# Moving the fourth query tile's normalisation into its own slot in two self attentions, with a signal for each transpose

### Which function is being tuned?

```python
q, k, v = split_heads(x @ Wq), split_heads(x @ Wk), split_heads(x @ Wv)
q, k = _apply_rope(q, cos, sin), _apply_rope(k, cos, sin)   # first layer only
scores = jnp.einsum('bhqd,bhkd->bhqk', q, k) / np.sqrt(128)
scores = jnp.where(causal, NEG_INF, scores)
attn = softmax(scores, axis=-1)
ctx = jnp.einsum('bhqk,bhkd->bhqd', attn, v)
x = _layernorm(x + ctx.reshape(b, s, 2048) @ Wo)
```

### What was edited?

In the self attentions the fourth tile's reciprocal, high half and remainder are computed in the fourth slot of the same unit, after its exponent, and no longer in the first slot of the next unit. On VectorE they come ahead of the V remainder (L1078) and the head's output (L1113); on ScalarE the high half comes ahead of the V copy (L781). The order on TensorE and SyncE is as before. In all attentions the transpose of the high half signals on `tr_hi` and that of the remainder on `tr_lo`: ScalarE waits for the first, VectorE for the second, TensorE for both. The loop over units is written for 4 units, 6 turns of 4, and 4 units, where it was 1, 7 turns of 4, and 3.

```diff
--- before.py
+++ after.py
@@ -154,7 +154,7 @@
         rope_sum, rope_hi, rope_lo = sem("rope_sum"), sem("rope_hi"), sem("rope_lo")
         s_mm, s_max, p_exp, r_inv, p_norm = sem("s_mm"), sem("s_max"), sem("p_exp"), sem("r_inv"), sem("p_norm")
         p_lo, o_mm, o_hi, o_lo = sem("p_lo"), sem("o_mm"), sem("o_hi"), sem("o_lo")
-        tr_in = [sem(f"tr_in{i}") for i in range(QT)]
+        tr_hi, tr_lo = [sem(f"tr_hi{i}") for i in range(QT)], [sem(f"tr_lo{i}") for i in range(QT)]
         y_mm, y_add, ln_var, ln_rstd, ln_x = sem("y_mm"), sem("y_add"), sem("ln_var"), sem("ln_rstd"), sem("ln_x")
         x_mm, x_hi, x_lo = sem("x_mm"), sem("x_hi"), sem("x_lo")
         out_ok = sem("out_ok")
@@ -210,11 +210,12 @@
                 for n in range(UNITS):
                     unit(n, None)
                 return
-            unit(0, None)
-            with engine.Fori(0, 7) as it:
+            for n in range(4):
+                unit(n, None)
+            with engine.Fori(0, 6) as it:
                 for i in range(4):
-                    unit(1 + i, it)
-            for n in range(UNITS - 3, UNITS):
+                    unit(4 + i, it)
+            for n in range(UNITS - 4, UNITS):
                 unit(n, None)
 
         def at(f, n, it):
@@ -429,10 +430,10 @@
                         sp.nop(nofuse=True)
                     sp.wait_ge(p_norm, at(count, n, it))
                     sp.nop(nofuse=True)
-                    sp.dma_start_transpose(m["pT"][0][:, qt, 0:w // P, :], m["ph"][:, qt % 2, 0:w]).then_inc(tr_in[qt], 16)
+                    sp.dma_start_transpose(m["pT"][0][:, qt, 0:w // P, :], m["ph"][:, qt % 2, 0:w]).then_inc(tr_hi[qt], 16)
                     sp.wait_ge(p_lo, at(count, n, it))
                     sp.nop(nofuse=True)
-                    sp.dma_start_transpose(m["pT"][1][:, qt, 0:w // P, :], m["pl"][:, qt % 2, 0:w]).then_inc(tr_in[qt], 16)
+                    sp.dma_start_transpose(m["pT"][1][:, qt, 0:w // P, :], m["pl"][:, qt % 2, 0:w]).then_inc(tr_lo[qt], 16)
 
                 def unit(n, it):
                     if n % 4 in (1, 2) and n // 4 < H // 2 - 1:
@@ -828,13 +829,13 @@
                     w = L.width(qt)
                     bn, bq = behind(n, qt, 2)
                     if bn >= 0:
-                        act.wait_ge(tr_in[bq], at(lambda n: 32 * (c["u"] + behind(n, qt, 2)[0] + 1), n, it))
+                        act.wait_ge(tr_hi[bq], at(lambda n: 16 * (c["u"] + behind(n, qt, 2)[0] + 1), n, it))
                     act.wait_ge(r_inv, at(lambda n: c["s"] + QT * n + qt + 1, n, it))
                     nc.scalar.activation(m["ph"][:, qt % 2, 0:w], m["p"][:, qt % 2, 0:w], ACT.Copy, scale=ri[:, qt % 2:qt % 2 + 1]).then_inc(p_norm, 1)
 
                 def unit(n, it):
                     for qt in range(QT):
-                        if n or qt:
+                        if qt or n and not L.causal:
                             rounded(*((n, it, qt - 1) if qt else (n - 1, it, QT - 1)))
                         act.wait_ge(s_max, at(lambda n: CREDIT + c["s"] + QT * n + qt + 1, n, it))
                         prob = m["p"][:, qt % 2, 0:L.width(qt)]
@@ -842,6 +843,8 @@
                             nc.scalar.activation(nb[:, qt % 2:qt % 2 + 1], m["mx"][:, qt % 2:qt % 2 + 1], ACT.Copy, scale=-1.0).then_inc(max_neg, 1)
                             act.wait_ge(max_neg, at(lambda n: QT * n + qt + 1, n, it))
                         nc.scalar.activation(prob, prob, ACT.Exp, scale=1.0 if L.rms else -1.0, bias=nb[:, qt % 2:qt % 2 + 1], accum_out=rs[:, qt % 2:qt % 2 + 1]).then_inc(p_exp, 1)
+                        if L.causal and qt == QT - 1:
+                            rounded(n, it, qt)
                         job_parts(n, it, qt, L.jobs(n, qt))
                         if qt == QT - 1 and n:
                             heads_out(n - 1, it)
@@ -861,7 +864,8 @@
                     if L.rms:
                         key_norms(-1, None, qt, L.jobs(-1, qt))
                 units(act, unit, L)
-                rounded(UNITS - 1, None, QT - 1)
+                if not L.causal:
+                    rounded(UNITS - 1, None, QT - 1)
                 if L.name in EARLY:
                     act.wait_ge(p_lo, c["s"] + QT * UNITS)
                 for k in EARLY.get(L.name, ()):
@@ -1143,7 +1147,7 @@
                     w = L.width(qt)
                     bn, bq = behind(n, qt, 2)
                     if bn >= 0:
-                        dve.wait_ge(tr_in[bq], at(lambda n: 32 * (c["u"] + behind(n, qt, 2)[0] + 1), n, it))
+                        dve.wait_ge(tr_lo[bq], at(lambda n: 16 * (c["u"] + behind(n, qt, 2)[0] + 1), n, it))
                     dve.wait_ge(p_norm, at(lambda n: c["s"] + QT * n + qt + 1, n, it))
                     dve.nop(nofuse=True)
                     nc.vector.scalar_tensor_tensor(out=m["pl"][:, qt % 2, 0:w], in0=m["p"][:, qt % 2, 0:w], scalar=ri[:, qt % 2:qt % 2 + 1],
@@ -1152,12 +1156,16 @@
                 def unit(n, it):
                     for qt in range(QT):
                         prior = (n, it, qt - 1) if qt else (n - 1, it, QT - 1)
-                        if n or qt:
+                        pending = qt or n and not L.causal
+                        if pending:
                             inverse(*prior)
                         scores(n, it, qt)
                         job_parts(n, it, qt, L.jobs(n, qt), ("QN",))
-                        if n or qt:
+                        if pending:
                             remainder(*prior)
+                        if L.causal and qt == QT - 1:
+                            inverse(n, it, qt)
+                            remainder(n, it, qt)
                         job_parts(n, it, qt, L.jobs(n, qt), ("K", "KN", "Q", "V"))
                         if qt == QT - 1 and n:
                             heads_out(n - 1, it)
@@ -1178,8 +1186,9 @@
                     if L.rope:
                         rotated(-1, None, qt, L.jobs(-1, qt))
                 units(dve, unit, L)
-                inverse(UNITS - 1, None, QT - 1)
-                remainder(UNITS - 1, None, QT - 1)
+                if not L.causal:
+                    inverse(UNITS - 1, None, QT - 1)
+                    remainder(UNITS - 1, None, QT - 1)
                 quantise_run(EARLY.get(L.name, ()))
                 heads_out(UNITS - 1, None)
                 quantise_run(LATER.get(L.name, ()))
@@ -1345,7 +1354,8 @@
                     if qt == 0:
                         pe.wait_ge(job_lo, at(lambda n: c["lo"] + L.before(n), n, it))
                         pe.wait_ge(o_lo, at(lambda n: CREDIT + c["u"] + n - 1, n, it))
-                    pe.wait_ge(tr_in[qt], at(lambda n: 32 * (c["u"] + n + 1), n, it))
+                    pe.wait_ge(tr_hi[qt], at(lambda n: 16 * (c["u"] + n + 1), n, it))
+                    pe.wait_ge(tr_lo[qt], at(lambda n: 16 * (c["u"] + n + 1), n, it))
                     v, blocks = L.kvslot(n), L.width(qt) // P
                     for kt in range(blocks):
                         last = three(ps[:, O_BANK + n % 2, qt * P:qt * P + P], lambda k: m["v"][k][:, v, kt, :], lambda k: m["pT"][k][:, qt, kt, :], kt == 0, kt == blocks - 1)
```

### Where does the old version spend its time?

The page is one execution under the profiler, slowest core; times in us unless marked ns, Lnnn a source line. Parts: engine busy times, 40 slices in busy tenths (PEclk is TensorE's granted clock), DMA queues, the critical chain, the costliest instruction groups (busy, mean ns, idle before and its releaser), DMA issues. The chain is left out here.

```text
span 2699.4 us, 58652 instructions
## 1 busy us (share of the span) xinstructions
PE 2454.4 (91%) x21584; PEld 1576.5 (58%) x21584; DVE 1853.7 (69%) x3371; ACT 1586.2 (59%) x2718; POOL 721.8 (27%) x671
## 2 busy tenths in 40 slices
PE   6888888989999999999778999999899999999974
PEld 4555555446666666666345666665466666665432
DVE  4676766657777777775556666666478888885597
ACT  4666666248778877785133555554167777774233
POOL 4565657611100111012233221214310000012201
PEclk8999998999999999999888999999999999999987
DMA  3333334516665566666340344335167777776400
GB/s 89 84 72 72 84 84 88 140 22 117 116 116 110 108 115 116 118 108 128 119 164 1 89 91 92 89 81 138 40 119 147 141 146 144 148 150 130 106 0 32
DMA packets 777604, 273.63 MB, mean 101 GB/s; under 512 B 746097, under 2 KB 748913, under 8 KB 775793
## 3 DMA queue, kind: packets, MB, share of 16 engines
q1 hardware_dynamic: 775696, 265.85, 46.8%
q0 software_dynamic: 1760, 5.77, 0.8%
HBM read 84.55 MB, written 6.44 MB: 34 GB/s over the span
## 5 line engine op out<-in xcount | busy, mean ns | idle before, releaser
L833 ACT ACTIVATE ph<-p,ri 128x1024 bf16<-128x1024 f32 (+4 forms) x512 | 437.4, 854 | 477.0 <-DVE ri L1139 398.1
L1149 DVE SCALAR_TENSOR_TENSOR pl<-p,ri,ph 128x1024 bf16<-128x1024 f32 (+4 forms) x512 | 511.9, 1000 | 141.4 <-issue 72.4
L1206 PE MATMUL ps<-wo_hi,v_hi 128*128 128x128 bf16 x2688 | 478.6, 220 | 59.7 <-DMA wo_lo<-pl 58.6
L1208 PE MATMUL ps<-wo_hi,v_lo 128*128 128x128 bf16 x2688 | 478.2, 220 | 0.0
L1207 PE MATMUL ps<-wo_lo,v_hi 128*128 128x128 bf16 x2688 | 478.1, 220 | 0.0
L844 ACT ACTIVATE p<-p,nb 128x1024 f32<-128x1024 f32 (+4 forms) x512 | 435.4, 850 | 46.3 <-DVE nb L1132 36.0
L1206 PEld LDWEIGHTS ps<-wo_hi,v_hi 128*128 128x128 bf16 x2688 | 263.5, 98 | 129.9 <-DMA wo_lo<-pl 80.7
L1206 PE MATMUL ps<-k_hi,q_hi 128*128 128x512 bf16 (+3 forms) x768 | 272.2, 354 | 36.9 <-DVE k_lo L1102 28.8
L1207 PEld LDWEIGHTS ps<-wo_lo,v_hi 128*128 128x128 bf16 x2688 | 263.7, 98 | 38.9
L1208 PE MATMUL ps<-k_hi,q_lo 128*128 128x512 bf16 (+3 forms) x768 | 271.9, 354 | 0.0
L1207 PE MATMUL ps<-k_lo,q_hi 128*128 128x512 bf16 (+3 forms) x768 | 271.9, 354 | 0.0
(11 more groups left out here) (191 smaller groups left out, 5831.8 us busy)
## 6 DMA issues: line engine op xcount, KB each, us to landing
raw_kv<-in_wkvself SPq DMA_DIRECT2D x32, 512.0 KB
raw_q<-in_wqself SPq DMA_DIRECT2D x32, 256.0 KB
wo_hi<-ph SPq DMA_TRANSPOSE x512
wo_lo<-pl SPq DMA_TRANSPOSE x512
raw_q<-in_woself SPq DMA_DIRECT2D x32, 256.0 KB
raw_q<-in_wqcross SPq DMA_DIRECT2D x32, 256.0 KB
raw_q<-in_wocross SPq DMA_DIRECT2D x32, 256.0 KB
raw_kv<-in_wkvcross SPq DMA_DIRECT2D x24, 256.0 KB
```

The costliest lines, as they stand in the source:

```text
L833: nc.scalar.activation(m["ph"][:, qt % 2, 0:w], m["p"][:, qt % 2, 0:w], ACT.Copy, scale=ri[:, qt % 2:qt % 2 + 1]).then_inc(p_norm, 1)
L1149: nc.vector.scalar_tensor_tensor(out=m["pl"][:, qt % 2, 0:w], in0=m["p"][:, qt % 2, 0:w], scalar=ri[:, qt % 2:qt % 2 + 1], in1=m["ph"][:, ...
L1206: nc.tensor.matmul(o, l(0), r(0), start=first, stop=False)
L1208: return nc.tensor.matmul(o, l(1), r(0), start=False, stop=last)
```

### How fast was the old version?

| what | before |
|---|---|
| median of 3 runs | 2695.97 us (2695.12 to 2696.59) |
| the profiled execution | 2701.27 us, span 2699.4 us |
| TensorE matmuls busy | 2454.4 us, 91% of the span |
| VectorE busy | 1853.7 us, 69% |
| ScalarE busy | 1586.2 us, 59% |
| GpSimd busy | 721.8 us, 27% |
| first self attention, 270 to 400 us: TensorE / VectorE / ScalarE busy | 112.41 / 90.74 / 87.15 us of 130 |
| first cross attention, 540 to 900 us: the same | 350.26 / 251.61 / 262.26 us of 360 |
| second self attention, 1700 to 1800 us: the same | 96.33 / 64.63 / 57.58 us of 100 |

### What happened to the run time?

The kernel now needs 1.4% more time.

The kernel after takes 2735.08 us (median of 4 runs, 2734.08 to 2739.54) against 2696.28 us beside it: a ratio of 1.0145, 95% interval 1.0128 to 1.0163. It is slower by 38.8 us. The profiled execution has a span of 2732.8 us, 33.4 us more than before.

What follows compares the result with a forecast made beforehand. The VectorE-ScalarE chain bounds the first self attention, while TensorE is nearly full in the second. 2696 + 34 (31 units at 1.1 us) - 10 (second self attention) = 2720 us, cross attentions unchanged; range 2694 to 2742 us.

Steps and rivals of the forecast that it cites:

- What bounds the stage: First self attention: VectorE-ScalarE chain sets the pace; TensorE waits 24.8 us for rotated keys' remainder, VectorE 0.4 us for scores.
- The size per unit: First self attention: fourth tile's scores to next unit's first rope copy, 4.9 us, becomes 5.9 to 6.4 us.
- handoffs: First self attention: VectorE's waits for the exponent and high half, formerly hidden, add 0.2 to 0.7 us per unit.
- The credit for the high half: First self attention: the 0.72 us high half leaves ScalarE's path after the first tile's scores; no separate credit stated.
- one length: First self attention: 4.9 us from fourth tile's scores to next unit's first rope copy, used for all units.
- the 10 us credited to the second self attention: Separate signals and an earlier fourth tile relieve TensorE's 16.2 us of waits for transposed probabilities; 10 us credited.
- that counterweight: Second self attention: the fourth tile follows the second's transposes more closely, against the credit; no size given.
- The way to the other side: First self attention's slack hides the move, second regains nearly all transpose waits: 2682 us; faster 0.17, same 0.10.

### Why was the prediction right in direction, and what its sum had wrong?

The measured outcome is a loss of 38.8 us, ratio 1.0145. Its main cause: in the first self attention the chain between VectorE and ScalarE sets the pace, and the change puts the fourth tile's high half and remainder into that chain, ahead of V's copy, V's remainder, the head's output and the next scores. With the tile moved in that stage alone the kernel took 1.0111 (1.0083 to 1.0140) of the time before; with the tile left in its old place, and the separate signals and the new loop kept, it took 0.9977 (0.9960 to 0.9995).

- **What bounds the stage.** The prediction read it from two waits: TensorE waited 24.8 us for the keys' remainder, VectorE 0.4 us for scores. It held. TensorE's wait for the keys rose to 37.5 us, and every unit grew by what its chain grew by: 1.77 us against 1.73 us in a long unit.
- **The size per unit.** It forecast 1.0 to 1.5 us more per unit, with 1.1 us in the sum, and 34 us for the stage. Measured were 0.7 us in short units and 1.77 us in long ones, and 33.6 us for the stage. Neither kind of unit lies in the forecast's span; that the total fits is in part luck, since the two misses cancel and the last unit gave 3.4 us back. It charged 0.75 us for the remainder and 0.2 to 0.7 us for handoffs. With the remainder alone put back behind the next scores the stage fell by 15.7 us, about 0.5 us a unit: only that much was the remainder. The other 20.0 us, about 0.7 us a unit, lie at the top of what was charged for handoffs, but came of an order that the prediction did not name: the high half stood ahead of V's copy on ScalarE. In the kernel with the remainder put back VectorE idled 1.3 us a unit for that copy. With the copies of V and of the head's output put ahead of the high half as well, the stage fell by a further 31.9 us (435.88 to 404.03 us), about 1.1 us a unit.
- **The credit for the high half.** The prediction let the high half leave the path after the first scores, as a small return. The kernel with reciprocal and high half in the fourth slot, the high half behind the copies of V and the head's output, and the remainder behind the next scores shows what that is worth: 11.8 us less than with the tile in its old place (404.03 against 415.84 us), about 0.4 us a unit. In the change it was overlaid by the losses.
- **Short and long units.** The prediction used one length, read in a long unit. The long ones are those in which GpSimd splits weights, every second one. The long unit's fourth remainder took 1.28 us, the short one's 0.75 us.
- **The step that failed: the 10 us credited to the second self attention.** The prediction credited TensorE's 16.2 us of waits for transposes there. The stage took 380.82 us after 380.53 us. The separate signals (with the new loop) do gain 4.0 us (376.52 us), and the move gives it back: with the tile moved in this stage alone it took 382.04 us, and with the remainder alone put back behind the next scores 376.19 us. With the move the fourth remainder follows the second tile's transpose closely: in 300 us of the stage VectorE waited 38.9 us for such transposes with the move in this stage and 12.1 us without, and the waits of TensorE's matmuls stayed at 17.9 and 17.8 us. By what path VectorE's waits reach TensorE is not shown. The prediction named that counterweight and gave it no number.
- **The rest of the miss.** Forecast were 24 us, measured 38.8 us. The credit that did not come is 10 us of the difference. The first self attention was forecast at 34 us and is 33.6 us in the traces; the remaining 5 us are the distance between the traces and the medians, for the profiled execution of the kernel before was 5.0 us above its median.
- **The way to the other side.** It was that the loop has slack. It has none: the wait for the same ScalarE copies moved along with them. In both kinds of unit VectorE waited 1.78 us for the first of these copies after, and 0.80 us before.

GpSimd in the long unit of the kernel after, beside the remainders of VectorE at 328.79 us (1.53 us) and 331.30 us (1.28 us):

```profile
327.46 2.44 POOL L515 TENSOR_TENSOR wkv_lo<-raw_kv,wkv_hi 128x1024 bf16<-128x1024 f32 x1
...
330.88 1.16 POOL L515 TENSOR_TENSOR wq_lo<-raw_q,wq_hi 128x512 bf16<-128x512 f32 x1
```

and the same two remainders of VectorE in the short unit that follows, where GpSimd has no such work:

```profile
343.95 0.62 DVE L1153 SCALAR_TENSOR_TENSOR pl<-p,ri,ph 128x384 bf16<-128x384 f32 x1
...
345.70 0.75 DVE L1153 SCALAR_TENSOR_TENSOR pl<-p,ri,ph 128x512 bf16<-128x512 f32 x1 [0.84 <-ACT ph L834]
```

Both remainders of the long unit begin inside a GpSimd operation and end 0.4 to 0.5 us after it (330.32 after 329.90 us, 332.58 after 332.04 us). Before the change the third tile's remainder took 1.53 us in long units too, so it adds nothing to the loss; the fourth one came at 311.71 us, with GpSimd done, and took 0.75 us. The Trainium skill, page "SBUF — State Buffer", section "Who interferes with whom", states that a Vector instruction with two SBUF inputs contends with a GpSimd instruction that reads SBUF, and that the port pair they share is an exclusive lock. The trace agrees: 1.28 us against 0.75 us. The same page of the Trainium skill states that a Vector instruction with at most one SBUF input does not contend with GpSimd, outside the modes that use two ports. The trace agrees with that too, in the kernel before, where V's remainder, which reads PSUM and one SBUF tensor, took 0.68 us beside a GpSimd operation. The row of VectorE, and then that of GpSimd, in the kernel before:

```profile
309.46 0.68 DVE L1078 TENSOR_TENSOR v_lo<-ps,v_hi 128x512 bf16<-128x512 f32 x1
...
309.10 0.92 POOL L509 TENSOR_SCALAR wq_hi<-raw_q 128x512 bf16<-128x512 f32 x1
```

The delay by GpSimd was read from the traces; no run removed it by itself. With the remainder alone put back behind the next scores, clear of GpSimd, it took 0.75 us in both kinds of unit, and the long unit fell by 0.8 us, the short one by 0.1 us.

What stays open: how much of a long unit's 1.77 us is GpSimd's delay of the fourth remainder, how the moved tile lengthens the second self attention without longer waits of TensorE's matmuls for transposes, and what the granted clock costs, 0.97 where it was 0.99, which was not tested by itself.

### What carries over to other kernels?

When two engines hand small results to each other and TensorE idles, the length of a stage is that of the chain, and in every timeline here each engine took its operations in the order of the program. An operation moved earlier is free only if nothing that another engine waits for stands behind it: here the moved reciprocal and high half cost about 0.7 us a unit with the high half ahead of V's copy, and gained about 0.4 us a unit with it behind the copies of V and the head's output, both against the old place. So ask of each engine's queue separately what comes right behind the new place, not only whether the operation itself is urgent.

### What did the runs show of the hardware?

VectorE operations that read two SBUF tensors took 0.62 us (128x384) and 0.75 us (128x512) alone, and 1.53 and 1.28 us when they began inside a GpSimd operation, while those with PSUM and one SBUF tensor kept their 0.68 us. This is no single case. In the first self attention after, from 90 to 460 us, the fourth remainder took 1.28 to 1.35 us in all 13 long units and 0.75 us in all 12 short ones. In the kernel before, in the same stretch, V's remainder took 0.68 to 0.69 us in 13 units in which it began inside a GpSimd operation, and 0.69 us in the 14 others.

A second thing not expected was how little the transposes' one signal mattered: with a signal for each transpose, and the new loop, the second self attention gained 4.0 us of 380.5 us.
